# Spare products beside the last logits and in the last waits, and scores that lead the logits by 21 steps in place of 23

### What is the reference?

```python
def _L0_conv_ref(x, qkv_w, proj_w, proj_b, ln_g, ln_b):
    ...
    x_norm = _layernorm(x_flat, ln_g, ln_b)
    qkv = x_norm @ qkv_w.T
    ...
    attn = jnp.einsum('bhnd,bhmd->bhnm', q, k) * scale
    attn = jax.nn.softmax(attn, axis=-1)
    out = jnp.einsum('bhnm,bhmd->bhnd', attn, v)
    ...
    out = out @ proj_w.T + proj_b
    out = out + x_flat
...
x = _L0_conv_ref(...)   # attention with 8 heads
x = _L1_conv_ref(...)   # whitening over groups of 16 channels, 10 Newton-Schulz iterations
x = _L2_conv_ref(...)   # attention with one head of 128 channels
x = _L3_conv_ref(...)   # upsample by 2, leaky ReLU, downsample by 2
```

### Which lines change?

- LAG is 21 in place of 23: the score of step t is made beside the logits of step t - 21. SHIFT_STEPS follows from it: the shift jobs stand at steps 60, 12, 28 and 44 in place of 58, 10, 26 and 42, and each row's DMA one step behind its job.
- In the last element, from step 43 on, where no scores are left, each logit product has a spare score beside it, into the banks of the scores; nothing reads it.
- In the drain three spare products (128 x 512, float32) stand behind the job spread0 and one behind the step after turn1. keep_busy is defined earlier for that, and multiplies weights in place of a half of h.
- The spare products ahead of up_w0 in the last iteration of stage B are 12 in place of 10.

```diff
-LAG = 23
+LAG = 21
...
-FILL = {"up_w0": 10, "down_h0": 10}
+FILL = {"up_w0": 12, "down_h0": 10}
...
+            def keep_busy(n):
+
+                for _ in range(n):
+                    nc.tensor.matmul(banks[:, 0, :], ident[:, :], w_raw[:, 0:4, :].rearrange("p t c -> p (t c)"), start=True, stop=True)
+
+            def spare_score(u, k):
+
+                if u == STEPS - LAG:
+                    pe.wait_ge(s_max, STEPS * B)
+                t = u + LAG
+                r = ROWS * (t % 2)
+                nc.tensor.matmul(banks[:, 2 * (t % 2) + k, :], qs[r:r + KROWS, NPAIR - 1, 0:P],
+                                 ks[r:r + KROWS, NPAIR - 1, k * HALF:(k + 1) * HALF], start=True, stop=True)
...
                         if t >= STEPS and nxt:
                             score(t - STEPS, k, i + 1)
+                        if t >= STEPS and this and not nxt:
+                            spare_score(u, k)
...
                     for name in jobs_at(i, u):
                         job(i, name)
+                    if u == step_a("spread0") and isinstance(i, int) and i == B:
+                        keep_busy(3)
+                    if u == step_a("turn1") + 1 and isinstance(i, int) and i == B:
+                        keep_busy(1)
...
-            def keep_busy(n):
-
-                for _ in range(n):
-                    nc.tensor.matmul(banks[:, 0, :], ident[:, :], half(h, 0), start=True, stop=True)
```

### What does the profiler show before the change?

The page is one execution under the profiler, slowest core; times in us unless marked ns, Lnnn a source line. Parts: engine busy times, 40 slices in busy tenths (PEclk is TensorE's granted clock), DMA queues, the critical chain, the costliest instruction groups (busy, mean ns, idle before and its releaser), DMA issues.

```text
span 2629.8 us, 48799 instructions
## 1 busy us (share of the span) xinstructions
PE 2467.9 (94%) x14260; PEld 1159.7 (44%) x14260; DVE 1824.5 (69%) x2067; ACT 1677.2 (64%) x3216; POOL 642.2 (24%) x741
## 2 busy tenths in 40 slices
PE   4999999999999999999999998899999999999997
PEld 2333333333333333333333333366555565565653
DVE  3887887888888888888888886345565555555562
ACT  1677777777777777777777776545544555445551
POOL 3322312312313313313213210022222222222220
PEclk8899999999999999999999998899999999999998
DMA  2132232232232232232232231104333343334324
GB/s 52 30 70 56 49 73 55 51 73 54 51 74 53 49 77 54 48 78 54 47 77 55 47 66 27 30 25 112 80 88 104 104 103 80 96 96 112 96 73 112
DMA packets 170802, 179.62 MB, mean 68 GB/s; under 512 B 36616, under 2 KB 137992, under 8 KB 170760
## 3 DMA queue, kind: packets, MB, share of 16 engines
q1 hardware_dynamic: 170184, 177.91, 29.5%
q10 hardware_dynamic: 576, 1.18, 0.3%
HBM read 67.81 MB, written 50.89 MB: 45 GB/s over the span
## 4 chain that ended last, share of the span: by engine, by line
PE 83%; ACT 8%; issue 3%; DVE 2%; SPq 1%; DMA 1%; POOL 1%; ACTq 0%; DVEq 0%; POOLq 0%
PE banks L1384 23%; PE banks L1396 19%; PE banks L1535 9%; PE banks L1522 6%; ACT probs L913 6%; PE banks L1546 4%; PE banks L1311 3%; PE banks L1490 2%; PE banks L1477 2%; PE banks L1274 2%; PE banks L1373 2%; PE banks L1321 1%; PE banks L1485 1%; PE banks L1456 1%; PE banks L1314 1%
## 5 line engine op out<-in xcount | busy, mean ns | idle before, releaser
L1113 DVE TENSOR_REDUCE neg_max<-banks 128x1 f32<-128x1024 f32 x1024 | 1233.4, 1221 | 286.4 <-PE banks L1373 285.0
L913 ACT ACTIVATE probs<-banks 128x512 f32<-128x512 f32 x2048 | 1094.4, 601 | 355.5 <-PE banks L1384 352.3
L1384 PE MATMUL banks<-qs,ks 50*128 50x512 f32 x2048 | 800.4, 457 | 73.9 <-ACT probs L913 65.0
L1373 PE MATMUL banks<-ks,qs 48*128 48x512 f32 x2048 | 798.8, 464 | 12.8 <-DMA ks<-parts 9.1
L1384 PEld LDWEIGHTS banks<-qs,ks 50*128 50x128 f32 x2048 | 330.6, 185 | 709.2 <-ACT probs L913 407.1
L1396 PE MATMUL banks<-probs,v_ones 128*32 128x512 f32 x4096 | 550.5, 610 | 0.0
L1373 PEld LDWEIGHTS banks<-ks,qs 48*128 48x128 f32 x2048 | 333.2, 188 | 40.3 <-DVE neg_max L1113 26.6
L1535 PE MATMUL banks<-probs,v_new 128*128 128x512 f32 x512 | 261.9, 609 | 0.0
L1522 PE MATMUL banks<-ks,qs 128*128 128x512 f32 x768 | 247.1, 433 | 1.3 <-ACT rest L984 1.2
L1200 DVE TENSOR_REDUCE neg_max<-banks 128x1 f32<-128x1024 f32 x128 | 156.6, 1224 | 128.6 <-PE banks L1522 128.3
L655 POOL TENSOR_SCALAR v_ones<-v_new 128x256 f32<-128x256 f32 x64 | 25.3, 405 | 592.7 <-PE banks L1396 537.9
(11 more groups left out here) (183 smaller groups left out, 2657.3 us busy)
## 6 DMA issues: line engine op xcount, KB each, us to landing
qs<-parts SPq DMA_DIRECT2D x384, 64.0 KB, 2.3
ks<-parts SPq DMA_DIRECT2D x366, 64.0 KB, 2.3
up_dram<-centered SPq DMA_DIRECT2D x64, 256.0 KB, 3.2
z_h<-up_dram SPq DMA_DIRECT2D x64, 256.0 KB, 4.3
down_dram<-parts SPq DMA_DIRECT2D x128, 128.0 KB, 2.2
v_ones<-down_dram SPq DMA_DIRECT2D x32, 512.0 KB, 4.8
x_in<-in_x SPq DMA_DIRECT2D x16, 512.0 KB, 3.3
heads_out<-pv SPq DMA_DIRECT2D x256, 32.0 KB
```

What stands on the lines that cost most here:

```text
L913: nc.scalar.activation(probs[:, g % RING, q, :], banks[:, ring_bank(i, j), :], ACT.Exp, scale=SCALE0).then_inc(s_exp, 1)
L1113: nc.vector.tensor_reduce(neg_max[:, p % 2, j, c:c + 1], banks[:, 2 * j:2 * j + 2, :].rearrange("n a m -> n (a m)"), AX_X, ALU.max, negate ...
L1373: ins = nc.tensor.matmul(banks[:, 2 * (t % 2) + k, :], qs[r:r + KROWS, p, c * P:(c + 1) * P], ks[r:r + KROWS, p, k * HALF:(k + 1) * HALF], ...
L1384: nc.tensor.matmul(bank, ks[r:r + KROWS + 2, p, c * P:(c + 1) * P], qs[r:r + KROWS + 2, p, k * HALF:(k + 1) * HALF], start=True, stop=True ...
```

### How long did it take before?

| | |
|---|---|
| time, median of 3 runs | 2633.17 us (2630.69 to 2636.94) |
| the profiled execution: its own time, its span | 2631.55 us, 2629.8 us |
| PE busy | 2467.9 us, 94% |
| DVE busy | 1824.5 us, 69% |
| ACT busy | 1677.2 us, 64% |
| chain that ended last | PE 83%, ACT 8%, issue 3% |
| granted TensorE clock, mean | 0.979 |

### What was expected?

In each element's 64 steps no engine was taken as full; a late input stops the in-order TensorE queue. 2633 + 40 for the row's waits - 6.5 of gains = about 2667 us, range 2623 to 2682.

### What happened to the run time?

The edit cost 1.0% of the run time.

| | before | after |
|---|---|---|
| time, median of 3 runs | 2633.17 us (2630.69 to 2636.94) | 2659.36 us (2656.12 to 2666.36) |
| ratio, 95% interval | | 1.0103, 1.0065 to 1.0140 |
| span of the profiled execution | 2629.8 us | 2657.6 us |
| chain that ended last | PE 83%, DMA 1%, the row's DMA in no line of the page | PE 80%, DMA 4%, of which the row's 2% |

The account below looks back on a forecast made before the run.

Parts of the forecast that it names:

- The wait for the row: Logits of step 16, elements 1 to 15: TensorE stands about 2.7 us for the second pair's shift row, +40 us in all.
- the other rows: Shift rows other than the second pair's: they keep about 1 us of room, an estimate.
- the small row does not overtake the large load: Step 13's queue: if it keeps order, the row issued behind the 512 KB load lands near 1497.8.
- The fill: Before the first logits: two steps of scores alone are lost, each at least one maximum of 1221 ns, -2 us.
- The drain: After the last scores: 1.5 us back from the last value products, perhaps 1 us more from products in the waits behind.
- The spare scores: Last element: they use the other half of the array rows and should hide beside the logits.
- the last value products: Last 16 value products, 3.64 us at the low clock: if the spare scores hold the clock, they give back 1.5 us.
- The two more products ahead of the up products: End of stage B: they close part of the 2.56 us gap; if they keep the clock, some -2 us, estimated.
- The rival: Small row DMA does not wait behind the load, lands about 2.3 us after issue: 2626 us; faster by over 0.2%: 0.22.

### Why the kernel got slower, and where the prediction was right and wrong

**The main cause.** With the scores leading by 21 steps the shift row of the second pair of heads is issued in step 13, behind a 512 KB load of the softmax inverses on the same queue, and the logits of step 16 wait for it. With the two DMAs exchanged, and the lead still 21, the kernel took 2631.5 us in place of 2659.4: the loss of 26 us is gone. With the lead at 23 and the row put behind the load the kernel took 2704.7 us against 2634.6. So it is the order of the two transfers, not the length of the lead. The wait itself is about half of the loss; the other half is TensorE's clock, which fell behind it.

**The wait for the row, forecast at 2.7 us in each of 15 elements, 40 us: the mechanism held, the size was too large, and a cost left out nearly made up for it.** Measured by the same jobs in both traces, elements 1 to 14 lost 32.2 us in steps 2 to 24. The wait itself was about 1.04 us per element (the six elements in which the clock held lost 0.8 to 1.5), 14.6 us in all; element 15, which the forecast counted too, had none. Two things of element 14 make the difference. Without the row's own issue of 1.4 us ahead of it, the load is issued 1.03 us behind the value products of step 11, not 2.25. And steps 11 to 15, which now hold the job of the row, take 6.42 us, not 5.38, so the logits want the row 1.04 us later. Put into the times of the kernel before: the load is issued at 1488.72 + 1.03 and releases the logits 7.40 us later, at 1497.15, where they are wanted at 1495.09 + 1.04 = 1496.13: 1.0 us. Of the other rows, which the forecast gave about 1 us of room, the change made one wait, in element 1, by 0.44 us.

**The clock behind the wait, of which the forecast said nothing: the step that was missing.** In 8 of the 14 elements the granted clock fell from 1.00 to 0.50 (2.4 to 1.2 GHz) behind the wait, and these lost 2.3 to 4.8 us, 17.6 us more in all than a wait of 1.04 us makes, an estimate: the waits differ, 0.65 to 1.50 us by the profile. With five spare products in the wait, and the row just as late, the clock fell in 2 elements and the kernel took 2646.4 us in place of 2659.4: 13 us, half of the loss, was the clock. The Trainium skill, page "TensorE: Matmul & The Clock Gate", section "HAM oscillation — how this bites in real kernels", tells of the same pattern, a loop in which TensorE's waits for DMAs bring the clock down, so that each burst behind a wait starts at the low level. This trace agrees in part: the waits drawn there are 3 to 5 us long and every burst is slow, while here waits of 0.65 to 1.50 us brought the clock down in 8 of 14 elements, and in element 14 it fell only 2.1 us into the burst.

**That the small row does not overtake the large load: right, and the forecast rested on it.** The logits came 7.4, 7.2 and 7.1 us behind the issue of the load in three kernels that issue the row 2.0, 1.0 and 2.0 us behind it; the time hangs on the load's issue and not on the row's. Issued ahead of the load, the row was there within 4.4 us and no logit of step 16 waited. The packets show it directly: in elements 1 to 14 of the changed kernel the row's first packet started 3.2 to 3.9 us behind its issue, in the last 0.2 to 0.7 us of the load's packets; with the row issued first it started 1.3 to 1.4 us behind the issue. So the row waited for its turn and did not share the DMA engines with the load from its issue on. The Trainium skill, page "DMA: Bandwidth & Descriptors", section "Queues, rings and completion order", says that what one engine issues is consumed in ring order on each DMA engine, though the completion of two transfers need not keep that order; the runs are in line with the first part, and none shows a completion out of order.

**The fill, forecast at -2 us: -4.0 us.** The first logits start at 75.1 us in place of 78.1, and another microsecond is gained by step 18 of the first element. The first part comes with every kernel whose lead is 21, 2.8 to 2.9 us in three. The second is not shown to come of the lead: with the lead at 23 and the spare products kept, steps 2 to 24 of the first element gained 0.85 us too.

**The drain, forecast at -2.5 us: -2.5 us net in this trace, of parts that were not foreseen, and not shown to come of the change.** The spare scores are not free: where they or later scores stand beside the logits, in steps 40 to 46 of the last element, the kernel lost 1.2 us. The clock held to the last value products, 2.10 us for 16 in place of 3.64, and in this trace 3.7 us were gained from step 46 to the Gram product of the drain. The value products took 2.10 to 2.11 us in all four profiles with the spare scores. The time up to the Gram product does not follow them: from step 40 on the kernel with products in the wait gained 2.5 us as well, but those with the row issued first and with the lead back at 23 lost 0.6 each, and the kernel before with only its row moved, which has no spare products there, gained 2.0. That the forecast of this part met its trace is chance as far as the runs show.

**The two more products ahead of the up products, forecast at -2 us: nothing.** The wait for z_h went from 2.56 to 1.84 us and the first 8 products took 1.12 us in place of 1.99, but the later ones ran at the low clock again. From the issue of the load of z_h to the issue of the last store it is 36.8 us (2617.77 to 2654.60) against 36.3 before (2590.54 to 2626.79). The stretch at the low clock is 17.1 us long in both; it only starts later, at 2625.9, 8.1 us behind the issue of that load in place of 6.4. Even the fast first 8 products are not shown to be the gain of the two more: the kernel before with only its row moved, with ten products there as before, had them in 1.09 us.

**The total.** 2667 us were forecast and 2659.4 measured, inside the range of 2623 to 2682. That the total came out so near is partly luck: 40 us of waiting stood in for 14.6 of waiting and 17.6 of clock. The rival, a row that does not wait, with 2626 us, is 5.5 us below what the exchanged order gives: with it the change is about neutral, ratio 0.9987 (0.9974 to 0.9999).

### What carries over to other kernels?

Before moving a product that feeds a small DMA, list what its issuing engine sends in the steps that it moves past: a small transfer that slips behind a large one comes when the large one does. A constant such as a lead in steps moves every DMA that is tied to it, and the rows of the trace (issue of the large one, its landing, the time at which the small one is wanted) tell the wait before the kernel is built, if the large one's own issue, which moves as well, is put where it will be. To the wait itself add the clock: where TensorE stands even for a microsecond, look in the windows behind it whether the granted clock fell, and price the busy stretch that follows at that level.

### What did the runs show of the hardware that was not expected?

- A wait of about a microsecond for a DMA, in a loop that keeps PE over 90% busy, can bring the granted clock from 1.00 to 0.50: in 8 of 14 elements with waits of 0.65 to 1.50 us by the profile, in 14 of 14 with waits of 1.8 to 2.6 us, in none of 14 without one, and in 2 of 14 where spare products filled the wait. The stretch at the low level lasted about 7 us in element 14, although PE was fully busy in it.
- The waits do not tell which element loses its clock: 1.50 us in element 8 and 0.96 in element 9 did not, 0.93 us in element 6 and 0.94 in element 14 did.
- An 8 KB transfer issued behind one of 512 KB released its reader 0.4 us behind that one's own reader, 6.2 us from its issue; ahead of it, it was there within 4.4 us. Its first packet moved 3.2 to 3.9 us behind its issue when it stood 2.0 us behind the load, 4.1 to 4.9 us when it stood 1.0 us behind it, and 1.3 to 1.4 us when it stood ahead.
